# Second layer's score units: three part products instead of six, two heads side by side in two row halves of the array

**Profile.** One profiled execution on the slowest core, in us unless ns is written; L12 is line 12 of the kernel. 1 busy time (PEld: TensorE's weight loads), 2 busy tenths in 40 slices (PEclk: granted clock), 3 DMA queues, 4 the chain that ended last, 5 costly groups with the idle time before them and its releaser, 6 DMA issues. The chain is left out here.

```text
span 1085.2 us, 18788 instructions
## 1 busy us (share of the span) xinstructions
PE 1010.9 (93%) x6628; PEld 765.6 (71%) x6628; DVE 732.6 (68%) x1518; ACT 625.7 (58%) x1138; POOL 503.3 (46%) x456
## 2 busy tenths in 40 slices
PE   6888888899999889999999999999999989998998
PEld 3666665466665556787778867888788668887887
DVE  5878865567667553256479968776698787873553
ACT  2778865466665664556368744443577544456443
POOL 3789966523331041113034427765344277766331
PEclk9989999899999999999999999999999999999999
DMA  9010022633332101200023210000232200000000
GB/s 299 18 32 2 1 73 68 178 96 96 97 96 68 53 28 39 68 2 20 1 79 98 84 45 1 1 1 1 78 98 79 79 1 1 1 1 1 20 30 30
DMA packets 37155, 55.97 MB, mean 52 GB/s; under 512 B 12551, under 2 KB 29511, under 8 KB 34759
## 3 DMA queue, kind: packets, MB, share of 16 engines
q1 hardware_dynamic: 34998, 54.25, 16.3%
q10 hardware_dynamic: 2064, 0.52, 0.2%
HBM read 45.34 MB, written 9.18 MB: 50 GB/s over the span
## 5 line engine op out<-in xcount | busy, mean ns | idle before, releaser
L1814 DVE TENSOR_REDUCE nm<-ps 128x1 f32<-128x320 f32 x256 | 114.2, 485 | 55.9 <-PE ps L837 53.5
L1261 ACT ACTIVATE pT<-ps 128x512 f32<-128x512 f32 (+1 forms) x144 | 73.8, 557 | 124.9 <-PE ps L1208 90.3
L2336 POOL TENSOR_TENSOR wl<-bun_m,wh 128x512 fp32r<-128x512 f32 x64 | 80.5, 1261 | 100.4 <-ACT wh L1261 100.4
L1217 PE MATMUL ps<-v,pT 128*128 128x256 f32 x512 | 118.8, 385 | 8.5 <-DVE xr L2095 4.9
L1217 PEld LDWEIGHTS ps<-v,pT 128*128 128x128 f32 x512 | 94.7, 190 | 27.1 <-ACT pT L1261 12.5
L2395 POOL TENSOR_TENSOR pn<-p,sm 128x1024 f32<-128x1024 f32 x32 | 60.9, 1904 | 82.6 <-DVE sm L2084 82.6
L989 PE MATMUL ps<-wb,hid_high 128*128 128x512 f32 x256 | 96.9, 416 | 0.0
L1264 ACT ACTIVATE p<-p 128x1024 f32<-128x1024 f32 (+1 forms) x64 | 68.3, 1067 | 46.3 <-DVE p L2076 43.2
L1264 ACT ACTIVATE pT<-ps 128x512 f32<-128x512 f32 x160 | 85.3, 607 | 15.8 <-PE ps L851 15.6
L837 PE MATMUL ps<-ks,qs 97*128 97x320 bf16 x256 | 69.9, 307 | 9.6 <-DVE nm L1814 6.3
L1899 DVE TENSOR_TENSOR hid_low<-hidf,hid_high 128x512 fp32r<-128x512 f32 x64 | 46.9, 734 | 42.8 <-ACT hid_high L1261 42.7
(11 more groups left out here) (242 smaller groups left out, 2683.8 us busy)
## 6 DMA issues: line engine op xcount, KB each, us to landing
bun_m<-in_heads SPq DMA_DIRECT2D x32, 515.0 KB, 3.5
ks<-k_parts SPq DMA_DIRECT2D x48, 160.0 KB
qs<-q_parts SPq DMA_DIRECT2D x48, 128.0 KB
q_parts<-qp SPq DMA_DIRECT2D x8, 384.0 KB, 3.4
k_parts<-kp SPq DMA_DIRECT2D x8, 384.0 KB, 2.8
w<-in_w SPq DMA_DIRECT2D x2, 1024.0 KB, 4.9
xr<-in_x SPq DMA_DIRECT2D x1, 2048.0 KB, 16.0
out<-xr SPq DMA_DIRECT2D x16, 128.0 KB, 1.7
```

The lines of the kernel that those rows point to most:

```text
L1217: last = mm(o, pT3[half][:, n, :], v3[:, bass.ds(i, 1), 4 * half + n, :], start=half == 0 and n == 0, stop=half == 1 and n == 3)
L1261: return nc.scalar.activation(o, x, ACT.Identity, bias=bias, scale=scale)
L1814: v.tensor_reduce(nm1[i % 2][:, t, h:h + 1], ps[:, u % 2, 0:KEYS1], X, ALU.max, negate=True).then_inc(D1t["maxima"].sem, 1)
L2336: g.tensor_tensor(wl3[m % 2][:, cols], bun[m % BUNS][:, cols], wh3[m % 2][:, cols].bitcast(F32), ALU.subtract).then_inc(GH["low"].sem, 1)
```

**Starting point.**

| what | number |
|---|---|
| time, median of 3 | 1086.92 us |
| span of the profiled execution | 1085.2 us |
| busy over the span: PE, DVE, ACT, POOL | 93%, 68%, 58%, 46% |
| PE busy in 240.00:280.00, 280.00:320.00, 320.00:360.00 | 39.76, 39.53, 37.64 us of 40 |
| DVE busy in the same three | 26.81, 29.19, 30.47 us |
| granted PE clock in the same three | 1.00, 1.00, 1.00 |
| score units L837, x256 | 69.9 us busy, first start 170.9, last 369.4 us |
| maxima L1814, x256 | 114.2 us busy, mean 485 ns |
| 160.00:200.00, PE at L837 waiting for the DMA of `ks` | 2.2 us, once |
| 200.00:360.00, PE at L837 waiting for the maxima | 4.3 us in 14 waits |

**Computes.**

```python
h = jnp.concatenate([x, latents], axis=1)          # 64 context rows, 256 latents
q = (latents @ q_w + q_b).reshape(b, k_len, NH, DH)
kv = (h @ kv_w + kv_b).reshape(b, p + k_len, NH, DH, 2)
kmat, v = (kv[..., 0], kv[..., 1])
attn = jnp.einsum('bkhd,bnhd->bhkn', q, kmat) / DH
full_mask = jnp.concatenate([attention_mask.astype(bool), jnp.ones((b, k_len), bool)], axis=-1)
attn = jnp.where(full_mask[:, None, None, :], attn, -jnp.inf)
attn = jax.nn.softmax(attn.astype(jnp.float32), axis=-1).astype(q.dtype)
attn_out = jnp.einsum('bhkn,bnhd->bkhd', attn, v).reshape(b, k_len, H)
```

**Patch.** The stack is laid out anew over 115 rows. The six products stand at rows 0, 16, 33, 64, 80 and 97; mask rows stand at 32 and 96, the two maximum rows at 49 and 50, and rows 51 to 63 hold zeros. For heads 0 to 7 the three leading products lie in rows 0 to 48, for heads 8 to 15 in rows 64 to 112. A unit contracts over those 49 rows alone, so over three products and a mask row. Units go in pairs, one from each half, issued one behind the other; a pair waits for both maxima of the pair before. Each product and operand is loaded by two transfers, 24 a batch, one for each half of the heads. The set-up of a buffer takes 7 transfers in place of 3, and GpSimd fills two mask rows in place of one. In the slots one `U` is now a pair. Pieces contract over all rows of the new stack.

```diff
@@ -28,10 +28,14 @@
 
 STACKED = ((0, 0), (0, 1), (1, 0), (1, 1), (0, 2), (2, 0))
 STACK = len(STACKED)
-STACK_DMAS = 2 * STACK
-MASK_ROW = STACK * 16
-MAX_ROW = MASK_ROW + 1
-STACK_ROWS = MAX_ROW + 2
+STACK_DMAS = 4 * STACK
+STACK_AT = (0, 16, 33, 64, 80, 97)
+MASK_ROWS = (32, 96)
+MAX_ROW = 49
+GAP = slice(MAX_ROW + 2, 64)
+UNIT_ROWS = (slice(0, MAX_ROW), slice(64, 64 + MAX_ROW))
+STACK_ROWS = 64 + MAX_ROW
+FIXED_DMAS = 5
 
 P = 128
 D = 256
@@ -51,7 +55,7 @@
 EPS0 = 1e-6
 
 H1, D1 = 16, 16
-QUADS, PIECES, UNITS = H1 // 4, 5, 2 * H1
+QUADS, PIECES, UNITS, PAIRS1 = H1 // 4, 5, 2 * H1, H1
 KEYS1 = S + SC
 SCALE1 = 1.0 / D1
 EPS1 = 1e-6
@@ -362,10 +366,11 @@
         D1t = tallies("l1_dve", own_dve, maxima=UNITS, max_low=1, inverse=2, heads=2, sums=1, squares=2,
                       mean=1, normed=1)
         G1 = tallies("l1_pool", own_pool, k_ctx_rest=1, k_ctx_mid=1, k_ctx_low=1, rows=2, values_zero=2, values_ones=2, q_rest=1, k_rest=1, q_mid=1, k_mid=1, q_low=1, k_low=1, values=1,
-                     mask=1, bias=1, root=1)
+                     mask=2, bias=1, root=1)
         dma_part = [sem(f"stored_parts_{t}") for t in range(2)]
         dma_part_ctx = sem("stored_parts_ctx")
         dma_stack = [sem(f"loaded_stacks_{t}") for t in range(3)]
+        dma_mask_rows = [sem(f"loaded_mask_rows_{t}") for t in range(3)]
         dma_max = sem("loaded_maxima")
 
         def mlp_counts(earlier, iterations, **names):
@@ -477,9 +482,9 @@
 
 
 
-        SLOT = ("U U k h K U U V U U Q U q U P U P U N U P U n P U P U B0 U P U B1 b0 U P P U V b1 U P U P P U P U T U t P U P P "
-                "U U J h h U P U V j U U W w P U U P r m V M P P h").split()
-        assert [SLOT.count(x) for x in "UPVh"] == [UNITS, QUADS * PIECES, QUADS, QUADS]
+        SLOT = ("U k h K U V U Q U q P U P N U P n P U P B0 U P B1 b0 U P P V b1 U P P P U P T U t P "
+                "P P U J h h U P V j U W w P U P r m V M P P h").split()
+        assert [SLOT.count(x) for x in "UPVh"] == [PAIRS1, QUADS * PIECES, QUADS, QUADS]
         OF_BATCH = dict(U=1, P=0, Q=3, K=3, W=1, T=-1, J=-1, N=-2, M=1, q=3, k=3, w=1, t=-1, j=-1, n=-2, m=1, r=-1,
                         B0=-1, B1=-1, b0=-1, b1=-1)
 
@@ -488,9 +493,9 @@
         SLOTS = range(EARLY - 3, B + 2)
 
 
-        SLOT_FIRST = ("e1 0A1 C0 C1 U U 0o0 0R0 C2 U U 0N0 C3 c0 U U 0H1 U U K k 0P1 U U U U 0Y1 C4 U U C5 U U 0o1 0R1 C6 U U "
-                      "C7 c1 U U 0N1 U U U U Q q U U U U W w U U U U M m").split()
-        assert SLOT_FIRST.count("U") == UNITS
+        SLOT_FIRST = ("e1 0A1 C0 C1 U 0o0 0R0 C2 U 0N0 C3 c0 U 0H1 U K k 0P1 U U 0Y1 C4 U C5 U 0o1 0R1 C6 U C7 c1 U 0N1 U U Q q U U W "
+                "w U U M m").split()
+        assert SLOT_FIRST.count("U") == PAIRS1
 
         def slot(n):
 
@@ -510,6 +515,9 @@
 
         def in_range(i):
             return 0 <= i < B
+
+        def unit_place(u):
+            return u // 4 + H1 // 2 * (u % 2), u // 2 % 2
 
 
 
@@ -560,10 +568,16 @@
                 settle(sp)
 
             def rows1(tiles):
+                n = GAP.stop - GAP.start
+                zeros = oz1[2 * H1:2 * H1 + n, :].unsqueeze(1)
                 for t in tiles:
-                    sp.dma_start(qs1[t][MASK_ROW:MASK_ROW + 1, :, :], oz1[0:H1, 0:S]).then_inc(dma_stack[t], 16)
-                    sp.dma_start(ks1[t][MASK_ROW:MASK_ROW + 1, :, 0:S], oz1[2 * H1:3 * H1, 0:S]).then_inc(dma_stack[t], 16)
+                    for row in MASK_ROWS:
+                        sp.dma_start(qs1[t][row:row + 1, :, :], oz1[0:H1, 0:S]).then_inc(dma_stack[t], 16)
                     sp.dma_start(ks1[t][MAX_ROW:MAX_ROW + 2, :, :], oz1[0:2 * H1, :]).then_inc(dma_stack[t], 16)
+                    for row in MASK_ROWS:
+                        sp.dma_start(ks1[t][row:row + 1, :, :], oz1[2 * H1:3 * H1, :]).then_inc(dma_mask_rows[t], 16)
+                    sp.dma_start(qs1[t][GAP, :, :], zeros[:, :, 0:S].broadcast_to([n, H1, S])).then_inc(dma_stack[t], 16)
+                    sp.dma_start(ks1[t][GAP, :, :], zeros.broadcast_to([n, H1, KEYS1])).then_inc(dma_stack[t], 16)
 
             def store1(i):
                 for kind, d in (("q", q_parts), ("k", k_parts)):
@@ -585,10 +599,12 @@
                     sp.wait_ge(dma_part_ctx, 16 * 3 * KT)
                 sp.wait_ge(dma_part[i % 2], 32 * (i // 2 + 1))
                 for n, (a, b) in enumerate(STACKED):
-                    rows = slice(n, MASK_ROW, STACK)
-                    for o, d, c in ((qs1, q_parts, a), (ks1, k_parts, b)):
-                        sp.dma_start(o[i % 3][rows, :, :].rearrange("d h n -> d (h n)"),
-                                     d[i, KT * c:KT * (c + 1), :, :].rearrange("k (d h) n -> (k d) (h n)", h=H1)).then_inc(dma_stack[i % 3], 16)
+                    for side in range(2):
+                        at, h = STACK_AT[(n + side * STACK // 2) % STACK], slice(side * H1 // 2, (side + 1) * H1 // 2)
+                        for o, d, c in ((qs1, q_parts, a), (ks1, k_parts, b)):
+                            sp.dma_start(o[i % 3][at:at + 16, h, :],
+                                         d[i, KT * c:KT * (c + 1), :, :].rearrange("k (d h) n -> (k d) h n", h=H1)[:, h, :]
+                                         ).then_inc(dma_stack[i % 3], 16)
 
             def load_maxima1(i):
                 wait(A1["max_high"], i)
@@ -826,16 +842,18 @@
                     normed_turned0(i, k)
 
 
-            def unit1(i, u):
-                if u == 0:
-                    pe.wait_ge(dma_stack[i % 3], 3 * 16 + STACK_DMAS * 16 * (i // 3 + 1))
-                    wait(G1["mask"], i)
-                wait(D1t["maxima"], i, u - 2)
-                if i == 0 and u < 2:
-                    wait(D0t["masked"], B - 1, 2)
-                h, t = u // 2, u % 2
-                mm(ps[:, u % 2, 0:KEYS1], qs1[i % 3][0:MASK_ROW + 1, h, t * P:(t + 1) * P], ks1[i % 3][0:MASK_ROW + 1, h, :],
-                   start=True, stop=True).then_inc(E1["scores"].sem, 1)
+            def unit1(i, k):
+                if k == 0:
+                    pe.wait_ge(dma_stack[i % 3], FIXED_DMAS * 16 + STACK_DMAS * 16 * (i // 3 + 1))
+                    wait(G1["mask"], i, 1)
+                    if i == 0:
+                        wait(D0t["masked"], B - 1, 2)
+                wait(D1t["maxima"], i, 2 * k - 1)
+                for side in range(2):
+                    h, t = unit_place(2 * k + side)
+                    rows = UNIT_ROWS[side]
+                    mm(ps[:, side, 0:KEYS1], qs1[i % 3][rows, h, t * P:(t + 1) * P], ks1[i % 3][rows, h, :],
+                       start=True, stop=True).then_inc(E1["scores"].sem, 1)
 
             def piece1(i, p):
                 g, r = p // PIECES, p % PIECES
@@ -1806,13 +1824,17 @@
                     normed0(i, k)
 
 
-            def maxima1(i, u):
-                h, t = u // 2, u % 2
+            def maximum1(i, u):
+                h, t = unit_place(u)
                 wait(E1["scores"], i, u)
                 if u == 0 and i >= 2:
                     wait(E1["max_turned"], i - 2)
                 v.tensor_reduce(nm1[i % 2][:, t, h:h + 1], ps[:, u % 2, 0:KEYS1], X, ALU.max, negate=True
                                 ).then_inc(D1t["maxima"].sem, 1)
+
+            def maxima1(i, k):
+                maximum1(i, 2 * k)
+                maximum1(i, 2 * k + 1)
 
             def heads_out1(i, t):
                 wait(E1["heads_back"], i, t)
@@ -2240,9 +2262,12 @@
                     wait(E1["pieces"], i - 3, QUADS * PIECES - 1)
                 wait(*own_work)
                 settle(pool)
-                alone1(G1["mask"], i, 0, g.tensor_copy(
-                    ks1[i % 3][MASK_ROW:MASK_ROW + 1, :, S:KEYS1],
-                    mask1[MASK_ROW:MASK_ROW + 1, i * SC:(i + 1) * SC].unsqueeze(1).broadcast_to([1, H1, SC])))
+                if i < 3:
+                    pool.wait_ge(dma_mask_rows[i], 2 * 16)
+                for side, row in enumerate(MASK_ROWS):
+                    alone1(G1["mask"], i, side, g.tensor_copy(
+                        ks1[i % 3][row:row + 1, side * H1 // 2:(side + 1) * H1 // 2, S:KEYS1],
+                        mask1[row:row + 1, i * SC:(i + 1) * SC].unsqueeze(1).broadcast_to([1, H1 // 2, SC])))
 
             pool.wait_ge(pdv.sem, pdv.now(0, "k0"))
             for step, i, k in steps0("K1 R-2 G-4 M2 M3 G-3 R-1 X0 X1 M4 M5", "R-2 G-4 M2 X0 X1 M3 G-3 R-1"):
```

**Outcome.** New time over old: 1.0392, so slower.

The changed kernel takes 1128.27 us (median of 4, 1127.80 to 1132.09) against 1086.82 us before in the same series: 41 us longer, a ratio of 1.0392 with a 95% interval of 1.0374 to 1.0409. The profiled execution has a span of 1129.8 us against 1085.2.

A forecast was written before the change was run, and what follows sets the result against it. TensorE was taken to set the pace, busy 37.6 to 39.8 of every 40 us. The old 1086.9 us plus 20 for seven longer slots and 15 for the start gave 1122; predicted 1121 us, range 1102 to 1134.

The forecast's parts named there:

- the start: At the layer's start, delay, extra set-up transfers and extra loads make the second batch's stack about 15 us later, all exposed.
- the first unit's later start: At the layer's start, 12 more loads put the first stack about 3 us past the first unit's 170.88 us.
- The loop's 1.3 us: Between pairs of score units: filling both banks and waiting for both reductions takes at least 1.3 us a pair.
- no load after the second batch's: Later batches' loads, 15 us of a 25 us slot, stay hidden.
- The two terms behind those 2.9 us: In each slot: stalls of 5.0 us more, less 2.1 us saved array time, make it 2.9 us longer.
- the stalls of a slot: In nine short gaps of a slot, TensorE's waits for reductions sum to about 5.7 us, against 0.7 before.
- 2.1 us saved by running side by side: On TensorE's array, a pair's halves run together, costing 0.14 us in place of 0.28: 2.1 us less per 16-pair slot.
- 3.5 us of earlier delay: Before the second batch's set-up and loads: some 3.5 us of delay, part of about 15 us later.
- 5 us of set-up: On SyncE's queue before the second batch's loads: 8 more set-up transfers add 5 us.
- 7.5 us of issue: On SyncE's queue for the second batch: 12 more loads, each occupying it for 0.63 us, add 7.5 us.

**Why the prediction was right in its outcome and wrong in several of its terms.**

**The outcome.** Forecast were 1121 us and a range of 1102 to 1134, with a 92% chance of slower; 1128 us were measured. The causes of the 41 us are two, each about half. First, the loop: a pair of score units fills both PSUM banks and waits for both reductions, so pairs can't follow in less than 1.3 us. With that wait and the new order alone in the old kernel, at full height and with the old transfers, the time was 1104.2 us against 1087.4, and six steady slots took 17.0 us more of the 18.1 us that they take more in the changed kernel. Second, the start: the second batch's stack (the parts of queries and keys that its units multiply) arrives late, and TensorE waits 15.65 us for it in place of 2.2, and then works at half clock for a while; the slot with that wait is 20.9 us longer. The work before it is 3.7 us longer, of which 1.8 are the first unit's later start (172.67 us in place of 170.88, waiting for its own stack, where about 3 were forecast) and the rest falls among the first batch's pairs.

**The loop's 1.3 us held.** The prediction built it from 0.34 us to the first reduction, 0.9 for two reductions and 0.06 for the restart. The changed kernel shows pairs at 310.72, 312.01 and 313.30, 1.29 us apart. A slot grew by 2.6 us where 2.9 were forecast. As forecast too, no load after the second batch's kept TensorE waiting: all its waits for stacks are the first batch's 1.43 us and the second's 15.65.

**The two terms behind those 2.9 us were both wrong, and cancelled; that the sum came within 0.3 us is luck.** The first term is the stalls of a slot, summed to 5.7 us, 5.0 more than before. It counted nine short gaps between pairs, one with nothing in it. A steady slot has eight, and the shortest of them holds a piece; gaps with nothing in them stand only at the layer's start and in the last two slots, which have no projections of later batches (361.52 to 362.81 us, for one). The prediction must have taken a pair at 0.14 us there: it priced pairs that don't run side by side at only 7 us more in all, which is half of 2.1 us in each of seven slots. Redone over the eight gaps with the durations of the kernel before, from start to start, an estimate of the stalls is 3.9 us with a pair at 0.14, and 2.8 us with a pair at 0.28. With the loop alone in the old kernel, where a pair takes 0.28, a slot grew by 2.2 us (27.47 against 25.25), and 2.8 less the 0.7 that was there before is 2.1. So the stalls were forecast almost 2 us a slot too high.

The other term, 2.1 us saved by running side by side (16 times 0.14 is 2.2), missed a price. Side by side itself is real: with both units in the same half the kernel took 1139.0 us, and a pair 0.37 us in place of 0.24. But a matmul over 49 rows beside full-height pieces costs about 0.1 us on entering and 0.1 on leaving, and the trace shows that the next weights are no longer loaded under the matmul before. With 49 rows as the only edit to the old kernel it took 1119.2 us, 33 us longer. The Trainium skill, page "TensorEngine Tiling (Array Packing)", section "Key Properties", says that changing the tiling mode, not just the tile, drains TensorE; the trace agrees, with 0.24 us from a half-height unit to the next matmul against 0.14. Beside a piece the balance for a pair is 0.28 us before against 0.24 + 0.1 after. A pair and a projection take 2.16 us (308.56 to 310.72) against 2.01 in the old kernel (278.61 to 280.62). A pair and the values' products take 1.68 (306.88 to 308.56) against 1.81 (276.80 to 278.61), and there the pair gains. In sum over a slot the array time that was to be won is a small loss. Where the loop binds neither gain nor loss shows, since TensorE is waiting there anyhow; so the loop alone gives 27.5 us a slot and the whole change 27.9, 0.4 more, where the prediction had about 1 us less.

A like price could be read in the old kernel, in which some pieces use 64 of the array's 128 columns: a unit took 0.24 us to such a piece, and 0.14 to a full one.

```profile
283.37 0.31 PE L837 MATMUL ps<-ks,qs 97*128 97x320 bf16 x1
283.61 0.41 PE L855 MATMUL ps<-qs,ks 99*64 99x256 bf16 x4
```

**Loop and switch hide each other.** With each unit waiting for its own bank in the changed kernel, the matmuls' waits for maxima fell from 25.0 to 7.3 us and the time only to 1123.2 us, 5 us less. The dearer array time stayed, and in the short gaps a part of the wait moved between the two units of a pair, which then no longer ran side by side. How the rest of that slot divides between the two was not tried apart.

**The start was forecast by the right chain and wrong links.** The prediction put the second stack about 15 us later, through 3.5 us of earlier delay, 5 us of set-up and 7.5 us of issue. In the trace the chain is 17.2 us longer, and the sizes of its links are others: the set-up starts 1.9 us later; from its start to the first load is 18.1 us in place of 8.6, as there are 14 transfers in place of 6 and the store behind them is slower; and from the first load's issue to the unit is 15.7 us in place of 10.1. Issue was forecast at 0.63 us apiece and took 0.46; in its place the DMA engines became the limit, with a share of 1.08 at 125 GB/s between 206 and 210 us:

```profile
206.00:210.00 4.00, 0.00 (x0) 0.00 (x0) 0.00 (x0) 0.00 (x0) 0.00 (x0) 0.50 1.08 125
```

Both causes were tried apart in the old kernel: product rows in 16 neighbouring partitions gave 1094.7 us, 24 half-sized loads 1098.8 us, each with a load of about 17 us. The longer set-up was not tried alone and rests on the trace.

**The clock was left out.** During the wait the granted clock falls to 0.50, which is 1.2 GHz, and it stays there until 220 us. In the windows behind, it rises to 0.62 and 0.81, and then it is low again:

```profile
228.00:232.00 4.00, 3.15 (x18) 0.97 (x19) 2.59 (x6) 1.98 (x5) 3.70 (x5) 0.50 1.03 119
...
240.00:244.00 4.00, 3.61 (x30) 1.31 (x30) 1.23 (x3) 0.38 (x3) 0.00 (x0) 0.57 0.00 0
```

Outside its wait that slot takes 34.0 us (49.68 less 15.65). With the pairs' wait alone in the old kernel, where TensorE waits 0.7 us for the stack, it takes 27.3. With each unit waiting for its own bank in the changed kernel, where the clock is back at 1.00 from 224 us on, it takes 28.2 (45.6 less 17.4). So about 7 us go with the low clock, and by that last comparison, in which the waits differ too, most of them with its second fall. The prediction fell short by about as much, but other misses in it cancel. The old kernel loses some here as well (0.50 between 196 and 204 us). The loop's short waits are followed by low clock in the steady slots too: the slot with 0.81 and 0.76 from 340 to 348 us takes 28.95 us in place of 27.86.

**What to carry to other kernels.**

Before matmuls are packed into halves of the array, count how often the order changes between half and full height: here a change costs about 0.1 us each way beside full-height pieces, and a pair of 320 columns saves only 0.14. If two banks are the double buffer between TensorE and the engine that empties them, issuing in pairs that need both banks turns an overlapped stream into a round trip; look at the shortest gap between pairs in the order, not at busy shares. And a new layout in memory is also a new transfer: check its size, its number and the partitions that it lands in, where the first consumer waits.

**What was not expected of the hardware.**

- The same 16 rows in 16 neighbouring partitions instead of every sixth kept the DMA engines full at 133 GB/s (share 1.15), where they had moved 234 GB/s at 0.81. One issue got shorter, 0.42 us in place of 0.59.
- In the old kernel, where a unit of 97 rows is followed by a piece of 64 columns, the next matmul starts 0.24 us after the unit in place of 0.14, as it does behind a unit of 49 rows.
- A bf16 matmul over 49 rows among full-height ones made the kernel 33 us slower than one over 97 rows.
- TensorE's granted clock fell to 0.50 in the 15.65 us wait and was back at 0.50 from 228 to 236 us, when TensorE was working with the loop's short waits between. It fell to 0.81 and 0.76 once more in a steady slot (340 to 348 us), where no stack was waited for and where the kernel before has 1.00.
